# Causal attention stage: four output products in one bank and one step, early projections in the values' bank, and the loop's release awaited at its top

## The chip, the cores and the metric

The kernel runs on one core of a Trainium2 chip, as one program with one instruction stream per engine: TensorE (PE; its weight loads are listed as PEld), VectorE (DVE), ScalarE (ACT), GpSimd (POOL) and SyncE (SP, which issues most DMAs). Engines wait for each other through semaphores. The metric is the device time of one execution in microseconds (us), smaller is better. All data are fp32.

## What is computed

Four sequences of 512 tokens with 128 features go through four sublayers, each followed by a residual sum and a LayerNorm:

```python
x = L0_attn_x                                   # (4, 512, 128)
x = _layernorm(x + _L0_attn_ref(x, ...))        # retention, 16 heads, gated
x = _layernorm(x + _L0_ffn_ref(x, ...))         # two layers of window attention + GEGLU
x = _layernorm(x + _L1_attn_ref(x, ...))        # causal attention, 16 heads of 8
x = _layernorm(x + _L1_ffn_ref(x, ...))         # ternary-weight gated MLP
```

The change is in the third sublayer and in the loop around all four:

```python
k, q = _layernorm(k, kln_g, kln_b), _layernorm(q, qln_g, qln_b)      # per head of 8
dot = jnp.einsum('bihd,bjhd->bhij', q * scale, k * scale)
att = jax.nn.softmax(jnp.where(causal, -jnp.inf, dot), axis=-1)
out = jnp.einsum('bhij,bjhd->bihd', att, v).reshape(B, T, E)
return jnp.einsum('bte,fe->btf', out, Wo) + bo
```

## The kernel before

A hardware loop runs two iterations, and each takes two sequences (b = 0 and 1, eight tiles of 128 tokens, g = 4b + t) through all four sublayers. Within an iteration every engine runs its own straight list of instructions, written by hand; only semaphores order one engine against another.

**The causal stage.** `causal()` exists once per engine and is paced by a table of 30 steps. A unit u (0 to 7) is four heads of one sequence and takes three steps. In a step PE runs `first_pass` (two fills of scores into a pair of banks each, L707, and their masks, L694), from which DVE takes row maxima (L1202), and, four steps later, `second_pass` (the scores again, transposed and with the maximum already inside, L726), of which ACT takes the exponential (L1529). `values` (L740) then sums into bank 7. Banks 0 to 5 rotate as three pairs among the fills. **Bank 6** holds everything else in turn, and each taker waits until the former content has been copied out: the transposes of one unit's queries and keys (`q_strips`, `k_strips`, `shifted_strips`, all recorded as L382 by a helper, copied out by ACT at L1331), the transposes of the head outputs (`head_outputs`, `gather`), the transposes of the second sequence's features (`features3(1)`, step 1), the projections of its four tiles (`project(4)` to `project(7)`, L657, steps 1 to 4), and the four output products of sequence 0 (`finish`, L761, one at the end of each of steps 19 to 22). A unit ends with DVE's maxima being turned into the `negmax` rows (L1213), so that instruction comes once in three steps.

**The finish of sequence 0.** After `gather` in step 18, `finish(t)` in step 19 + t multiplies tile t by the output weights into bank 6; DVE adds the residual (L1233, 128x128) in the next step, after that step's maxima, and that sum releases the bank (`z3_ready`). Two slots of `z` hold the sums for the norms.

**The loop's end.** Each engine drains, adds one to `arrived`, waits for `go`, adds one to `settle` and jumps back (`pair_end`, L290, with L853 as PE's loop line). SP sees all four arrive, adds to `go` (around L1861), sees them settle and takes the counters down for the next iteration.

Of the kernel before, what the change touches and what calls it, by code (L numbers as in the profile page):

```python
# [21 lines left out]
P = 128  # L22
S = 512
NT = 4
# [41 lines left out]
def build(nc, x, wts, rows, consts, out):  # L66
    with ExitStack() as ctx:
# [46 lines left out]
        def c_(name):  # L114
# [56 lines left out]
                    ("oS", 512), ("oN", G * D), ("cen", 1024), ("sq", 512), ("z", 256), ("ss", 32), ("t", 128),  # L171
# [9 lines left out]
        z3 = a3["z"].rearrange("p (i d) -> p i d", i=2)  # L181
# [148 lines left out]
        FINISH_AT = {GATHER_AT + 1 + g: g for g in range(NT)}  # L330
        FINISHED_AT = {s + 1: g for s, g in FINISH_AT.items()}
# [47 lines left out]
        def _(pe):  # L379
# [271 lines left out]
            def causal():  # L651
# [105 lines left out]
                def finish(g, bank=None):  # L757
                    b, t = divmod(g, NT)
                    pe.wait_ge(oNT_ready, b + 1)
                    bank = take(pe, ("wo3", g), [(z3_ready, g + 1)], bank=bank)  # L760
                    pe.matmul(bank[:, 0:P], hT[:, b, tile(t)], w_("wo3"), start=True, stop=True).then_inc(pe_wo3, 1)  # L761
# [11 lines left out]
                for s in range(END):  # L773
# [30 lines left out]
                for g in range(NT, G):  # L804
                    finish(g)
# [47 lines left out]
            with pe.Fori(0, 2) as it:  # L853
                retention()
# [7 lines left out]
                pair_end(pe, it)  # L862
# [3 lines left out]
        def _(dve):  # L866
# [287 lines left out]
            def causal():  # L1154
# [73 lines left out]
                def finish(g):  # L1228
                    dve.wait_ge(pe_wo3, g + 1)
                    dve.wait_ge(xb3_ready, 1)  # L1230
                    if g >= 2:
                        dve.wait_ge(xM_ready, 2 * G + g - 1)
                    dve.tensor_tensor(z3[:, g % 2, :], held(("wo3", g))[:, 0:P], xi[:, g, :], ALU.add)\  # L1233
                        .then_inc(z3_ready, 1)
                    dve.wait_ge(z3_ready, g + 1)
                    norm_stats(LN3 + g, [z3[:, g % 2, :]])
                    if g % NT:
                        norm_apply(LN3 + g - 1, xM[:, g - 1, :], z3[:, (g - 1) % 2, :]).then_inc(xM_ready, 1)
# [10 lines left out]
                for s in range(END):  # L1249
# [10 lines left out]
                    for g in LOW_AT.get(s, ()):  # L1260
                        low(g)
                    if s in FINISHED_AT:
                        finish(FINISHED_AT[s])
                    if s == NORMED3_AT:
                        norm_apply(LN3 + NT - 1, xM[:, NT - 1, :], z3[:, (NT - 1) % 2, :]).then_inc(xM_ready, 1)
# [5 lines left out]
                for g in range(NT, G):  # L1271
                    finish(g)
                norm_apply(LN3 + G - 1, xM[:, G - 1, :], z3[:, (G - 1) % 2, :]).then_inc(xM_ready, 1)
# [43 lines left out]
            with dve.Fori(0, 2) as it:  # L1317
                retention()
# [6 lines left out]
                pair_end(dve, it)  # L1325
# [3 lines left out]
        def _(act):  # L1329
# [145 lines left out]
            def causal():  # L1475
# [70 lines left out]
                for s in range(END):  # L1546
                    if s == FEATURES3_AT:
                        features(3, 1)
                    if s in PROJECT_AT:
                        projected(PROJECT_AT[s])  # L1550
# [424 lines left out]
```

## Time and profile before

| | |
|---|---|
| device time, three runs | 1075.64, 1075.51, 1070.86 us (median 1075.51) |
| the profiled execution | 1070.83 us, of which 1069.1 us are the span of the records |
| PE busy | 890.9 us (83%) |
| DVE, ACT, POOL busy | 661.4, 489.6, 477.7 us |
| the chain that ended last | PE 54%, DVE 27%, POOL 7%, ACT 5%, issue 5% |

Busy time is the time in which an engine had an instruction under way; the chain is followed back from the last instruction, at each step to what released it. The granted clock (PEclk) is the share of full speed that TensorE was given: 1.00 is 2.4 GHz, 0.50 is 1.2 GHz. Times in the rows are us from the start of the span unless they are marked ns.

### The profile page before, as it was taken

What the parts mean: (1) busy time and instruction counts of PE and PEld (TensorE: products, weight loads), DVE (VectorE), ACT (ScalarE), POOL (GpSimd) and SP (SyncE); (2) the same over time, 40 slices, a digit from 0 to 9 for tenths busy, and PEclk for the clock granted to TensorE, in tenths of its full rate; (3) what the DMA queues carried; (4) which work ended last, traced back from release to release, by engine and by line L of the source; (5) the groups of instructions that cost most, each with busy time, mean ns of one, the idle gap of its engine ahead of it and who ended that gap; (6) DMA issues with size and microseconds to landing.
All of it is one profiled execution on the core that took longest, in us unless ns stands there. A gap on an engine that the chain in (4) does not pass through costs nothing.

```text
span 1069.1 us, 19050 instructions
## 1 busy us (share of the span) xinstructions
PE 890.9 (83%) x6808; PEld 541.6 (51%) x6808; DVE 661.4 (62%) x1696; ACT 489.6 (46%) x1010; POOL 477.7 (45%) x501
## 2 busy tenths in 40 slices
PE   6867998799847887899887679987998478879998
PEld 3544666466634444444545447664666334444445
DVE  5888794689675664340258878856886755643302
ACT  4114764566434563542141157645764345635421
POOL 4677881488431322210156678814884304212101
PEclk9998999999976697799989989999999666977999
DMA  9101010111000000000000011001100000000000
GB/s 362 45 2 31 17 26 2 23 25 27 2 0 1 1 2 1 1 1 20 18 6 2 2 31 26 17 1 31 27 16 2 0 1 1 2 1 1 1 20 21
DMA packets 11636, 21.67 MB, mean 20 GB/s; under 512 B 1424, under 2 KB 6928, under 8 KB 11024
## 3 DMA queue, kind: packets, MB, share of 16 engines
q1 hardware_dynamic: 11248, 18.60, 5.9%
q10 hardware_dynamic: 288, 1.78, 0.4%
q8 instruction: 58, 0.95, 0.4%
q14 instruction: 42, 0.34, 0.1%
HBM read 11.87 MB, written 1.05 MB: 12 GB/s over the span
## 4 chain that ended last, share of the span: by engine, by line
PE 54%; DVE 27%; POOL 7%; ACT 5%; issue 5%; DMA 1%; POOLq 0%; SPq 0%; DVEq 0%; ACTq 0%
PE bank L822 10%; PE bank L382 9%; PE bank L740 4%; DVE arena L1202 4%; PE bank L637 3%; PE bank L812 3%; PE bank L707 2%; PE bank L726 2%; DVE arena L1050 2%; PE bank L501 2%; DVE arena L885 2%; DVE arena L943 2%; POOL arena L1696 2%; POOL arena L1704 2%; PE bank L694 2%
## 5 line engine op out<-in xcount | busy, mean ns | idle before, releaser
L382 PE MATMUL bank<-consts_sb,arena 128*128 128x128 f32 x1040 | 162.7, 299 | 109.7 <-DVE arena L893 24.5
L382 PEld LDWEIGHTS bank<-consts_sb,arena 128*128 128x128 f32 x1040 | 125.1, 152 | 182.4 <-issue 82.8
L1331 ACT ACTIVATE arena<-bank 128x512 f32<-128x512 f32 (+2 forms) x300 | 145.7, 559 | 150.9 <-PE bank L382 84.0
L1616 POOL TENSOR_TENSOR rstd<-vareps,neghalf 128x1 f32<-128x1 f32 x96 | 53.0, 553 | 245.6 <-DVE vareps L880 244.1
L1202 DVE TENSOR_REDUCE arena<-bank 128x2 f32<-128x1024 f32 (+3 forms) x128 | 98.1, 818 | 77.6 <-PE bank L694 77.1
L1761 POOL TENSOR_SCALAR_AFFINE_SELECT arena<-arena 128x256 f32<-128x256 f32 x128 | 51.0, 411 | 169.7 <-ACT arena L1529 166.9
L1696 POOL TENSOR_TENSOR arena<-arena,neghalf 128x16 f32<-128x16 f32 x32 | 93.1, 2908 | 64.1 <-DVE arena L1052 63.9
L822 PE MATMUL bank<-arena,weights 128*128 128x512 f32 x256 | 111.9, 594 | 1.6 <-ACT arena L1585 1.6
L501 PE MATMUL bank<-weights,x_features 128*128 128x512 f32 x192 | 99.9, 635 | 12.4 <-DVE arena L1065 6.4
L1529 ACT ACTIVATE arena<-bank 128x1024 f32<-128x1024 f32 (+1 forms) x96 | 81.6, 881 | 35.2 <-PE bank L726 34.7
L1449 ACT ACTIVATE arena<-bank,arena 128x128 f32<-128x128 f32 x256 | 69.7, 383 | 48.5 <-DVE arena L1093 48.4
L822 PEld LDWEIGHTS bank<-arena,weights 128*128 128x128 f32 x256 | 48.0, 190 | 61.0 <-issue 57.4
L1704 POOL TENSOR_TENSOR arena<-arena 128x512 f32<-128x512 f32 x56 | 71.2, 1271 | 2.2
L1585 ACT ACTIVATE arena<-bank,weights 128x512 f32<-128x512 f32 x32 | 22.0, 687 | 99.4 <-PE bank L822 99.4
L726 PE MATMUL bank<-q_strips_shifted,k_strips 32*128 32x512 f32 (+3 forms) x256 | 49.0, 473 | 17.4 <-DVE arena L1202 16.6
L740 PE MATMUL bank<-arena 128*32 128x256 f32 (+3 forms) x512 | 58.3, 560 | 3.2 <-ACT arena L1331 1.8
L1709 POOL TENSOR_TENSOR arena<-arena 128x512 f32<-128x512 f32 x56 | 58.5, 1045 | 4.4
L878 DVE BATCH_NORM_STATS2 bn<-bank 128x6 f32<-128x128 f32 x16 | 4.7, 294 | 87.4 <-PE bank L836 87.4
L1093 DVE TENSOR_REDUCE arena<-bank 128x4 f32<-128x512 f32 x64 | 41.0, 683 | 22.0 <-PE bank L577 22.0
L501 PEld LDWEIGHTS bank<-weights,x_features 128*128 128x128 f32 x192 | 33.6, 200 | 39.0 <-issue 16.6
L1665 POOL TENSOR_TENSOR arena<-arena,neghalf 128x16 f32<-128x16 f32 x16 | 48.4, 3022 | 2.5 <-DVE arena L982 2.4
L1050 DVE TENSOR_REDUCE arena<-arena 128x16 f32<-128x1024 f32 x32 | 38.8, 1213 | 17.0 <-ACT arena L1398 17.0
(169 smaller groups left out, 1652.7 us busy)
## 6 DMA issues: line engine op xcount, KB each, us to landing
arena<-arena SPq DMA_DIRECT2D x56, 130.0 KB, 2.3
weights<-wts_dram SPq DMA_DIRECT2D x1, 2824.0 KB, 19.0
weights<-wts_dram SPq DMA_DIRECT2D x1, 1817.0 KB, 13.0
weights<-wts_dram SPq DMA_DIRECT2D x1, 1561.0 KB, 9.1
arena<-x_dram SPq DMA_DIRECT2D x6, 256.0 KB, 3.0
consts_sb<-consts_dram ACTq DMA_DIRECT2D x1, 1226.5 KB, 7.1
out_dram<-x_inner SPq DMA_DIRECT2D x16, 64.0 KB, 1.5
consts_sb<-consts_dram SPq DMA_DIRECT2D x1, 768.0 KB, 4.1
```

The source lines that it names most:

```text
L382: mm = pe.transpose(bank[:, i * P:(i + 1) * P], src, ident)
L501: pe.matmul(bank[:], hT[:, b, t * P:(t + 1) * P], w_(f"qkv2_{l}")[:, 512 * j:512 * j + 512], start=True, stop=True).then_inc(done, 1)
L726: mm = pe.matmul(psum[2 * i + n][:, at:at + (NT - t) * P], kS[rows, u % 3, t * P:(t + 1) * P], qS2[rows, u % 2, t * P:S], start=(at == 0), ...
L740: mm = pe.matmul(psum[7][32 * h:32 * h + 32, t * P:S], vp[:, 4 * b + t, 4 * quad + h, :], PT3[group][:, h, at:at + (NT - t) * P], start=(t ...
L822: mm = pe.matmul(bank[:], w_(name)[:, 512 * c + k * P:512 * c + (k + 1) * P], src[:, b, c, :], start=(c == 0), stop=(c == 3))
L1050: link(dve.tensor_reduce(ss2[:, g % 2, :], sq2.rearrange("p (h d) -> p h d", d=D2), AX, ALU.add))
L1202: ins = dve.tensor_reduce(mx3[:, u % 2, t, 2 * p:2 * p + 2], scores[:, :, at:at + (t + 1) * P], AX, ALU.max)
L1331: return act.activation(dst, src, ACT.Copy)
L1449: ins = act.activation(sm2[:, g % 2, h, :], held(("S", n, c))[:, m * P:(m + 1) * P], ACT.Exp, bias=a2["nb"][:, 4 * c + m:4 * c + m + 1], s ...
L1529: act.activation(PT3[group][:, 2 * p:2 * p + 2, 0:wide], pair_view(place["B", f])[:, :, 0:wide], ACT.Exp).then_inc(E_ready, 1)
L1696: pool.tensor_tensor(rn2[:, g % 2, :], ss2[:, g % 2, :], neghalf[:].to_broadcast([P, 16]), ALU.pow).then_inc(rn_ready, 1)
L1704: pool.tensor_tensor(straight2[:, at], straight2[:, at], swapped2[:, at], ALU.add)\
```

## The change

Three edits:

1. The finish of sequence 0 becomes `finish_first()`: in step 19, between `values` and `q_strips`, all four products go into one bank 6, and one DVE sum of 128x512 (`summed_first`) takes them out after step 19's maxima. `z` gets four slots. The norms of the four tiles stay where they were, in steps 20 to 23. The finish of sequence 1 behind the stage (`finish(t)`, rotating banks) keeps its work.
2. `features3(1)` and `project(4..7)` go to bank 7 instead of 6 (`values` first uses bank 7 in step 5). The projections move to the end of their steps on PE, behind the shifted, query and key strips, and ACT's copies (`projected`) move behind its own strips likewise.
3. The wait for `go` moves from the loop's bottom to its top (`pair_begin`): engines drain, report and jump at once. For the first iteration SP adds to `go` once, behind its start-up DMA issues.

```diff
-        def pair_end(eng, it):
-            eng.drain().then_inc(arrived, 1)
+        def pair_begin(eng, it):
             eng.wait_ge(go, it + 1)
             eng.sem_inc(settle)
+
+        def pair_end(eng):
+            eng.drain().then_inc(arrived, 1)
...
-        FINISH_AT = {GATHER_AT + 1 + g: g for g in range(NT)}
-        FINISHED_AT = {s + 1: g for s, g in FINISH_AT.items()}
+        FINISH_AT = GATHER_AT + 1
+        FINISHED_AT = {FINISH_AT + 1 + g: g for g in range(NT)}
...
                 def features3(b):
-                    bank = take(pe, ("xT", 2 + b), [(xT_ready, 2 + b + 1)], bank=6)
+                    bank = take(pe, ("xT", 2 + b), [(xT_ready, 2 + b + 1)], bank=6 + b)
...
+                def finish_first():
+
+                    pe.wait_ge(oNT_ready, 1)
+                    bank = take(pe, ("wo3", 0), [(z3_ready, 1)], bank=6)
+                    for t in range(NT):
+                        mm = pe.matmul(bank[:, t * P:(t + 1) * P], hT[:, 0, tile(t)], w_("wo3"), start=True, stop=True)
+                    mm.then_inc(pe_wo3, 1)
...
-                    if s in PROJECT_AT:
-                        pe.wait_ge(xT_ready, 4)
-                        project(PROJECT_AT[s], 6)
                     if s in Q2_AT:
                         shifted_strips(Q2_AT[s])
                     second_pass(fills_b(s))
                     if s in V_AT:
                         values(*V_AT[s])
+                    if s == FINISH_AT:
+                        finish_first()
                     if s in Q_AT:
                         q_strips(Q_AT[s])
...
                     if s in K_AT:
                         k_strips(K_AT[s])
+                    if s in PROJECT_AT:
+                        pe.wait_ge(xT_ready, 4)
+                        project(PROJECT_AT[s], 7)
                     if s == GATHER_AT:
                         gather(0)
-                    if s in FINISH_AT:
-                        finish(FINISH_AT[s], 6)
...
+                def summed_first():
+
+                    dve.wait_ge(pe_wo3, 1)
                     dve.wait_ge(xb3_ready, 1)
...
+                    dve.tensor_tensor(z3[:], held(("wo3", 0))[:].rearrange("p (t d) -> p t d", t=NT), xi[:, 0:NT, :],
+                                      ALU.add).then_inc(z3_ready, 1)
...
             sp.sem_inc(xi_free)
+            sp.sem_inc(go)
             with sp.Fori(0, 2) as it:
```

PE's list in steps 19 to 21 of the causal stage, before (the strips and head outputs are the `L382` rows, each with three more behind it; `z3_ready` is given by DVE's sum, `qS_ready` by ACT's copy of the query strips, `mx_ready` by DVE's maxima):

```order
L740 MATMUL bank<-arena 32x256 x3
L382 MATMUL bank<-consts_sb,arena 128x128 [waits oNT_ready,strips_ready]
L382 MATMUL bank<-consts_sb,arena 128x128 x3
L761 MATMUL bank<-weights,x_features 128x128 [waits qS_ready,oNT_ready]
L707 MATMUL bank<-k_strips,q_strips 128x256 [waits mx_ready]
...
L382 MATMUL bank<-consts_sb,arena 128x128 [waits oS_ready,z3_ready]
L382 MATMUL bank<-consts_sb,arena 128x128 x3
L761 MATMUL bank<-weights,x_features 128x128 [waits oN_ready,oNT_ready]
L707 MATMUL bank<-k_strips,q_strips 128x512 [waits mx_ready,kS_ready,qS_ready]
...
L382 MATMUL bank<-consts_sb,arena 128x128 [waits z3_ready,negmax_ready]
```

and the same steps of PE now:

```order
L742 MATMUL bank<-arena 32x256 x3
L764 MATMUL bank<-weights,x_features 128x128 [waits oNT_ready]
L764 MATMUL bank<-weights,x_features 128x128 x3
L384 MATMUL bank<-consts_sb,arena 128x128 [waits z3_ready,strips_ready]
L384 MATMUL bank<-consts_sb,arena 128x128 x3
L709 MATMUL bank<-k_strips,q_strips 128x256 [waits mx_ready]
...
L384 MATMUL bank<-consts_sb,arena 128x128 [waits oS_ready,qS_ready]
L384 MATMUL bank<-consts_sb,arena 128x128 x3
L709 MATMUL bank<-k_strips,q_strips 128x512 [waits mx_ready,kS_ready,qS_ready]
...
L384 MATMUL bank<-consts_sb,arena 128x128 [waits oN_ready,negmax_ready]
```

The products stand once, ahead of the query strips, and the wait on `z3_ready` is at those strips alone; the head outputs of step 20 and the shifted strips of step 21 no longer wait for a sum.

PE's list in steps 1 to 3, before (`v3_ready` is ACT's copy of a projection, `kS_ready` and `qS_ready` those of strips):

```order
L382 MATMUL bank<-consts_sb,x_tokens 128x128 [waits xM_ready,kS_ready]
L382 MATMUL bank<-consts_sb,x_tokens 128x128 x3
L657 MATMUL bank<-weights,x_features 128x384 [waits xT_ready]
L382 MATMUL bank<-consts_sb,arena 128x128 [waits v3_ready,strips_ready]
...
L657 MATMUL bank<-weights,x_features 128x384 [waits qS_ready,xT_ready]
...
L657 MATMUL bank<-weights,x_features 128x384 [waits v3_ready,xT_ready]
L382 MATMUL bank<-consts_sb,arena 128x128 [waits v3_ready,negmax_ready]
```

and now:

```order
L384 MATMUL bank<-consts_sb,x_tokens 128x128 [waits xM_ready,xf_ready]
L384 MATMUL bank<-consts_sb,x_tokens 128x128 x3
L384 MATMUL bank<-consts_sb,arena 128x128 [waits kS_ready,strips_ready]
L384 MATMUL bank<-consts_sb,arena 128x128 x3
L659 MATMUL bank<-weights,x_features 128x384 [waits xT_ready]
...
L659 MATMUL bank<-weights,x_features 128x384 [waits v3_ready,xT_ready]
...
L384 MATMUL bank<-consts_sb,arena 128x128 [waits qS_ready,negmax_ready]
```

The strips wait only for other strips, the projections only for each other and for their features.

PE's list at the loop's top and bottom, before:

```order
L853 UNCONDITIONAL_BRANCH [waits consts_loaded0]
L382 MATMUL bank<-consts_sb,arena 128x128 [waits x_first0]
...
L291 REGISTER_ALU
L853 REGISTER_ALU [waits go]
L853 COMPARE_AND_BRANCH
```

and now:

```order
L862 UNCONDITIONAL_BRANCH [waits consts_loaded0]
L862 ISA
L384 MATMUL bank<-consts_sb,arena 128x128 [waits go,x_first0]
...
L862 REGISTER_ALU
L862 COMPARE_AND_BRANCH
```

The wait for `go` stands behind the jump, in front of the first matmul of an iteration, and of the first iteration too.

## Rows read from the trace of the kernel before

**Rows 1.** The page's part 4: the chain that ended last, by engine.

```profile
PE 54%; DVE 27%; POOL 7%; ACT 5%; issue 5%; DMA 1%; POOLq 0%; SPq 0%; DVEq 0%; ACTq 0%
```

**Rows 2.** Stretches: us, busy by engine with instructions, granted clock, DMA share, GB/s.

```profile
367.00:411.50 44.50, 36.78 (x354) 20.15 (x352) 27.21 (x49) 27.39 (x39) 11.32 (x28) 1.00 0.00 1
411.50:418.40 6.90, 6.19 (x30) 3.09 (x30) 2.97 (x11) 2.50 (x4) 2.05 (x5) 0.51 0.00 0
418.40:421.80 3.40, 1.22 (x10) 0.71 (x10) 2.11 (x3) 0.00 (x0) 0.00 (x0) 0.99 0.00 0
421.80:442.20 20.40, 18.59 (x112) 9.18 (x112) 8.81 (x28) 7.79 (x11) 5.51 (x13) 0.50 0.00 1
...
954.20:974.70 20.50, 18.45 (x112) 9.18 (x112) 9.04 (x28) 7.79 (x11) 5.51 (x13) 0.50 0.00 1
```

**Rows 3.** DVE's timeline: start, duration, instruction; L1213 ends a unit.

```profile
388.43 0.17 DVE L1213 TENSOR_SCALAR negmax<-arena 128x16 fp32r<-128x16 f32 x1
399.93 0.17 DVE L1213 TENSOR_SCALAR negmax<-arena 128x16 fp32r<-128x16 f32 x1
414.69 0.18 DVE L1213 TENSOR_SCALAR negmax<-arena 128x16 fp32r<-128x16 f32 x1
434.32 0.17 DVE L1213 TENSOR_SCALAR negmax<-arena 128x16 fp32r<-128x16 f32 x1
```

**Rows 4.** PE's timeline, steps 18 to 22; in brackets the wait and its releaser.

```profile
406.35 0.63 PE L382 MATMUL bank<-consts_sb,arena 128*128 128x128 f32 x4 [0.78 <-ACT k_strips L1331]
...
409.28 0.50 PE L726 MATMUL bank<-q_strips_shifted,k_strips 32*128 32x512 f32 x2 [0.82 <-DVE arena L1202]
...
411.72 0.77 PE L761 MATMUL bank<-weights,x_features 128*128 128x128 f32 x2 [0.78 <-ACT q_strips L1331]
...
418.68 0.46 PE L761 MATMUL bank<-weights,x_features 128*128 128x128 f32 x2 [0.77 <-DVE arena L1224]
...
422.52 1.09 PE L382 MATMUL bank<-consts_sb,arena 128*128 128x128 f32 x4 [2.62 <-DVE arena L1233]
...
425.92 0.80 PE L761 MATMUL bank<-weights,x_features 128*128 128x128 f32 x2
```

**Rows 5.** Four products back to back (PE timeline); a DVE sum of 128x512 (line's instructions, ns).

```profile
458.21 1.05 PE L761 MATMUL bank<-weights,x_features 128*128 128x128 f32 x8
L943 DVE TENSOR_TENSOR arena<-bank,consts_sb x64: 680/681/692, 23.5 to 602.2; 128x512 f32<-128x512 f32 x64
```

**Rows 6.** PE's and ACT's timelines, steps 1 to 5, and two stretches around them.

```profile
306.00:333.00 27.00, 15.39 (x66) 8.97 (x66) 19.68 (x52) 8.05 (x27) 7.88 (x9) 0.50 0.00 1
...
324.31 1.62 PE L657 MATMUL bank<-weights,x_features 128*128 128x384 f32 x2 [0.78 <-ACT x_features L1331]
...
326.94 1.09 PE L382 MATMUL bank<-consts_sb,arena 128*128 128x128 f32 x4 [1.01 <-ACT arena L1331]
...
339.93 1.28 ACT L1529 ACT_TABLE_LOAD   x1
...
342.39 0.38 PE L707 MATMUL bank<-k_strips,q_strips 32*128 32x256 f32 x2 [1.40 <-ACT arena L1529]
...
343.30:367.00 23.70, 21.39 (x121) 10.65 (x122) 15.27 (x40) 12.73 (x29) 10.86 (x21) 0.50 0.01 1
```

**Rows 7.** The loop's turn, by line (ns, first and last start us); PE's first work behind it.

```profile
L290 PEldq DRAIN  x2: 2200/2200/2200, 529.8 to 1062.3; - x2
L1861 SPq DRAIN  x2: 7/7/7, 535.0 to 1067.4; - x2
L853 PEldq COMPARE_BRANCH  x2: 79/1714/3348, 535.3 to 1067.7; - x2
538.78 1.94 PE L382 MATMUL bank<-consts_sb,arena 128*128 128x128 f32 x8 [6.86 <-issue]
```

**Rows 8.** The start: PE's first work, and SP's last instruction ahead of its loop.

```profile
8.63 1.99 PE L382 MATMUL bank<-consts_sb,arena 128*128 128x128 f32 x8 [8.63 <-DMA arena<-x_dram]
L1821 SPq EVENT_SEMAPHORE  x1: 17/17/17, 11.9 to 11.9; - x1
```

More of the change, by code:

```diff
@@ L755, in gather, with finish @@
                         .then_inc(pe_oN, 1)
[L757 to L761, printed above, removed]
+                def finish_first():
[4 more added lines that the diff above has]
+                    mm.then_inc(pe_wo3, 1)
+                def finish(t):
+                    pe.wait_ge(oNT_ready, 2)
+                    bank = take(pe, ("wo3", NT + t), [(z3_ready, t + 2)])
+                    pe.matmul(bank[:, 0:P], hT[:, 1, tile(t)], w_("wo3"), start=True, stop=True).then_inc(pe_wo3, 1)
                 pe.wait_ge(centred3, 1)
@@ L803, in causal @@
                 hidden(0, 3)
-                for g in range(NT, G):
-                    finish(g)
+                for t in range(NT):
+                    finish(t)
             def hidden(b, k, places=(None, None)):
@@ L853, in _ @@
             with pe.Fori(0, 2) as it:
+                pair_begin(pe, it)
                 retention()
@@ L861, in _ @@
                 mlp()
-                pair_end(pe, it)
+                pair_end(pe)
         @block.vector
@@ L1226, in weighted, with summed, normed, applied @@
                         .then_inc(oN_ready, 1)
-                def finish(g):
-                    dve.wait_ge(pe_wo3, g + 1)
+                def summed_first():
+                    dve.wait_ge(pe_wo3, 1)
                     dve.wait_ge(xb3_ready, 1)
-                    if g >= 2:
-                        dve.wait_ge(xM_ready, 2 * G + g - 1)
-                    dve.tensor_tensor(z3[:, g % 2, :], held(("wo3", g))[:, 0:P], xi[:, g, :], ALU.add)\
-                        .then_inc(z3_ready, 1)
[L1235 to L1238, printed above, removed]
+                    dve.tensor_tensor(z3[:], held(("wo3", 0))[:].rearrange("p (t d) -> p t d", t=NT), xi[:, 0:NT, :],
+                                      ALU.add).then_inc(z3_ready, 1)
+                def summed(t):
+                    dve.wait_ge(pe_wo3, t + 2)
+                    dve.wait_ge(xM_ready, 2 * G + t + 1)
+                    dve.tensor_tensor(z3[:, t, :], held(("wo3", NT + t))[:, 0:P], xi[:, NT + t, :], ALU.add)\
+                        .then_inc(z3_ready, 1)
+                def normed(g):
+                    b, t = divmod(g, NT)
+                    dve.wait_ge(z3_ready, t + 2 if b else 1)
+                    norm_stats(LN3 + g, [z3[:, t, :]])
+                    if t:
+                        applied(g - 1)
+                def applied(g):
+                    norm_apply(LN3 + g, xM[:, g, :], z3[:, g % NT, :]).then_inc(xM_ready, 1)
                 for g in range(NT):
@@ L1261, in causal @@
                         low(g)
+                    if s == FINISH_AT:
+                        summed_first()
                     if s in FINISHED_AT:
-                        finish(FINISHED_AT[s])
+                        normed(FINISHED_AT[s])
                     if s == NORMED3_AT:
-                        norm_apply(LN3 + NT - 1, xM[:, NT - 1, :], z3[:, (NT - 1) % 2, :]).then_inc(xM_ready, 1)
+                        applied(NT - 1)
                     if s in WEIGHTED_AT:
@@ L1270, in causal @@
                     hidden(k)
-                for g in range(NT, G):
-                    finish(g)
-                norm_apply(LN3 + G - 1, xM[:, G - 1, :], z3[:, (G - 1) % 2, :]).then_inc(xM_ready, 1)
+                for t in range(NT):
+                    summed(t)
+                    normed(NT + t)
+                applied(G - 1)
             def hidden(i):
@@ L1317, in _ @@
             with dve.Fori(0, 2) as it:
+                pair_begin(dve, it)
                 retention()
@@ L1560, in causal @@
                         k_strips(K_AT[s])
+                    if s in PROJECT_AT:
+                        projected(PROJECT_AT[s])
                     if s in OUT_AT:
@@ L1601, in _ @@
             with act.Fori(0, 2) as it:
+                pair_begin(act, it)
                 retention()
@@ L1787, in _ @@
             with pool.Fori(0, 2) as it:
+                pair_begin(pool, it)
                 retention()
```

12 lines of the change are left out of this document (5 added, 7 removed).

## The prediction

> **What bounds the kernel now.** I read the chain that ended last first, then the granted clock by stretches, then the causal stage's timelines of PE and DVE, then the loop's turn. The chain is PE for 54% and DVE for 27% [rows 1]: in most stages the two alternate, one waiting for what the other releases, and a wait on either is paid. In the causal stage this has a steady rhythm. A unit ends with one L1213, and an undisturbed unit takes 399.93 - 388.43 = 11.5 us. The two units with the finish of sequence 0 take 14.76 and 19.63 us [rows 3], 11.4 us more than two regular ones, once per iteration. PE's rows say why: the products stand in single file with strips and head outputs in bank 6, and each taker waits for the former content. The worst, 2.62 us, is a strip waiting for DVE's sum L1233, which DVE reaches only after that step's maxima [rows 4].
>
> The clock adds to it. From 367.0 to 411.5 PE is busy 36.78 of 44.5 us and the granted clock is 1.00. It falls to 0.51 at 411.5, after the three waits of 0.78, 0.82 and 0.78 us; returns at 418.4; falls again at 421.8, after a stretch in which PE was busy 1.22 of 3.40 us; and stays at 0.50 (1.2 GHz) for 20.4 us. The second iteration shows the same spell from 954.2 [rows 2].
>
> The base is the profiled execution, 1070.83 us (span 1069.1 and 1.7 around it). It stands beside the fastest of the three runs and 4.7 us under their median.
>
> **The finish, per iteration.** Step 19: out go the wait and the product, 0.78 + 0.77 = 1.55 [rows 4]. In come four products back to back, 1.05 [rows 5], and a wait of the query strips for DVE's sum. That wait isn't in the trace. DVE's 128x512 sum out of a bank takes 0.68 [rows 5], and a wait for ACT's copy of the same bank took 0.78 [rows 4], so I take 0.9 for sum and hand-over; 0.78 is the lower bound, and 2.62, if the sum again has to stand behind maxima, the upper. Nothing says it must: in this step DVE's maxima are over when the second pass's fill starts (that fill's 0.82 wait was for them [rows 4]), and the four products follow later. Behind the waiting strips on PE is the whole of step 20. Step 19 becomes 1.05 + 0.9 - 1.55 = 0.4 longer.
>
> Step 20: the wait 0.77 and the product 0.46 go, -1.23. Step 21: the 2.62 and a product of 0.80 go; but what is late next is DVE's maxima, on which a fill of the second pass waits 0.82 in step 19 [rows 4], so I give 0.8 back: -2.6. Step 22: a product, -0.80 (the 0.80 of step 21's row twice). Sum in serial work: 0.4 - 1.23 - 2.6 - 0.8 = -4.2. With the new wait at its upper bound it is -2.5. The wider `z` frees the sums of sequence 1 from a wait on slots; they stand in the shadow of the MLP, so I cost them at nothing, and at nothing too if that shadow were gone, since only a wait is removed.
>
> Clock: the unit of 19.63 us contains 0.77 + 0.46 + 2.62 + 0.80 + 0.80 = 5.45 of waits and products, and 19.63 - 5.45 = 14.18 against a regular 11.5. These 2.7 us are the price of the low clock, which held for 418.40 - 414.69 + 434.32 - 421.80 = 16.2 us of it [rows 2, 3]: 0.165 us per us. The gather with its 0.78 wait, the 0.82 and a wait like the third stay, so I expect the fall at 411.5 to stay. The stretch before 421.8, where PE idled 2.2 us, is what the change fills, and I take the second spell as gone: 20.4 x 0.165 = -3.4. **The finish: -4.2 - 3.4 = -7.6.** Its bounds are -2.5 (upper wait, both spells) and -9.5: the whole 11.4 goes except gather (0.63 + 0.78), products and new wait (1.95), and the spell's last 7.9 us come on top with 1.3.
>
> **The early projections, per iteration.** The waits that bank 6 caused there are 0.78 and twice 1.01 (one row stands for both), and the 1.40 of the first pass behind ACT's late exponential, which itself stood behind strips, a projection's copy and a table load of 1.28 us [rows 6]. That is 4.2. The first 0.78 and 1.01 lie where DVE is busy 19.68 of 27.0 us and PE 15.39 [rows 6]: PE would wait there for maxima instead. I take the other two, 1.01 + 1.40 = **-2.4**, with bounds 0 and -4.2. Cover: bank 7 is idle until `values` of step 5, and ACT's later copies of projections feed only `values` and statistics, which come steps later. At what end the bank is released is no issue: its former content, in the window layers, was read before step 1. The stretch 343.3 to 367.0 runs at 0.50 with PE busy 21.39 of 23.7 us [rows 6]; I leave its clock as it is.
>
> **The loop.** At the turn PE's last work ends with its drain at 529.8 + 2.2 = 532.0. The taken branch costs PE 3.35 us (the one not taken 0.08) and begins at 535.3, after `go` at 535.0; the first matmul follows 0.13 behind it, at 538.78 [rows 7]. Now the jump runs from 532.1 to 535.45, beside the drains of the others, and the first matmul starts at about 535.6: -3.2. The bound is 0 if the jump doesn't overlap. At the start, though, `go` is added behind SP's last start-up issue at 11.9, where PE had begun at 8.63 [rows 8]: +3.4, with a lower bound of 0 if a later wait swallows it. At the end nothing is gained, since SP ends last. **Together +0.2**, once per run, bounds -3.2 and +3.4.
>
> The Trainium skill ("Advanced Engine Details and Errata", Control Flow Timing) puts a compare-and-branch at about 108 ns; by that the turn would give back only 0.1 and the sum would be 1054. PE's row of 3.35 us decides against it here; the skill's "Runtime: NRT & Kernel Launch" (Instruction fetch mechanics) says that a taken branch out of the fetched pages stalls on a fetch, which agrees with a taken branch that costs forty times one not taken.
>
> **Sum.** 1070.83 + 0.2 - 2 x 2.4 - 2 x 7.6 = 1051.0. The runs' median stood 4.7 above the profiled execution; I add half of it, since I can't tell which of the two the changed kernel's time will be nearer to: **1053 us**.
>
> **Rivals.**
> - *The clock stays up through the finish, and returns earlier in the stage.* The finish gives -9.5. Of the 23.7 us at half clock behind step 5, two thirds go: 2.6 on top of B's -2.4, so -5.0. Time: 1070.83 + 0.2 - 2 x 14.5 = 1042 (1044 with half the distance to the median). For it: PE is denser in both places. Against: three waits of about 0.8 around the gather remain, and PE was 90% busy in 343.3 to 367.0 without the clock's return before its end. 0.15.
> - *Serial gain only.* The new wait and the ones left let the clock fall for as long as before, and DVE's maxima take what the early projections free: finish -4.2, projections -1. Time: 1070.83 + 0.2 - 10.4 = 1061 (1063). For it: after the fall at 421.8 the clock stayed low for 20.4 us with PE 91% busy [rows 2]. Against: the fall followed a stretch with PE 36% busy, which would be gone. The Trainium skill ("TensorE: Matmul & The Clock Gate", A second HAM failure mode) tells of small idles between matmul groups that cycle through PSUM banks and make the clock oscillate; by it the new wait on bank 6 alone would keep the spell, which is this rival. The stretch from 367.0 to 411.5, at 1.00 with waits of up to 0.82 in it, speaks against that. 0.17.
> - *Slower: the clock doesn't return at 367.* The moved projections and strips shift what PE does ahead of the return; if that leaves the clock at 0.50, the 44.5 us that ran at 1.00 [rows 2] take 14.18 / 11.5 = 1.23 times as long, +10.3 in each iteration. With the finish at -2.5 (its wait at the upper bound then too) and the projections at 0: 1070.83 + 0.2 + 2 x 7.8 = 1087; with -4.2 and -2.4, 1078. It decides from a granted clock near 0.5 in more than half of that stretch. Nothing in the profile speaks for it but that the clock's return comes late. 0.05.
> - *The jump isn't hidden* (the change doesn't do there what it says): -3.2 becomes 0, 1054 (1056). Against: nothing but PE's own drain stands ahead of the jump. 0.08.
>
> **How the numbers follow.** Forecast 0.55, clock kept 0.15, serial only 0.17, jump 0.08, slower 0.05. The forecast's own range is 1046 to 1060, from -9.5 to -5 for the finish and 0 to -4 for the projections, not all at once. For 8 in 10 it reaches to the kept clock at 1043 and to the serial case at 1066. A measurement tells 0.5%, 5.4 us. All cases but the slower one end over 0.5% under the median, the serial one with its unfavourable bounds (finish -2.5, projections 0: 1066, against the median still 0.9%) too, unless the clock costs some of it: faster 0.90, same 0.06, slower 0.04.
>
> **What would show it.** Right: the two units with the finish near 14 and 12 us instead of 14.76 and 19.63; the query strips of step 19 with a wait of about 0.9 on DVE's sum, and no wait on it in step 21; clock 1.00 from about 418 on; no wait of 1.40 ahead of step 5's fills; the first matmul at about 12.0 at the start, and 3.6 us from PE's last work to its first at the turn. Wrong: a clock of 0.5 past 420, waits on DVE's maxima of 2 us in steps 20 to 22, or a turn as long as before.

## The result, and the profile after

| | before | after |
|---|---|---|
| device time, median of ten runs each | 1072.27 us (1070.31 to 1079.11) | 1045.52 us (1036.71 to 1050.49) |
| ratio of the runs | | 0.9726, 95% interval 0.9689 to 0.9762 |
| the profiled execution, its span | 1070.83, 1069.1 us | 1044.91, 1043.2 us |
| PE busy | 890.9 us | 870.6 us |
| mean granted clock of the profiled execution | 0.903 | 0.932 |

The change makes the kernel faster by 2.74%, some 29 us of 1072. The forecast was 1053 us, 22.5 under the median of three runs shown then. The time lies 0.5 below the lower end of the forecast's own range, 1046 to 1060, and inside the wider one, 1043 to 1066; between the profiled executions, for which the sum was made, 25.9 us went where the sum had 19.8. One thing is new at first sight: PE has the same 6808 matmuls and is busy 20 us less. Time that PE saves in the same matmuls is in the main the clock's, not a wait's. One run below, of the finish alone, took 1070.39 us against 1049.88 to 1059.42 for its six others; it is left out of the ratio as a slow one.

The chain that ended last (part 4 of the page after), beside [rows 1]; the mix has hardly moved:

```profile
PE 53%; DVE 29%; POOL 7%; issue 5%; ACT 4%; DMA 1%; SPq 0%; POOLq 0%; DVEq 0%; ACTq 0%
```

**The finish.** DVE's timeline of the changed kernel, its L1223 (L1213 in [rows 3]) that ends a unit, first iteration (the first three rows) and second (the last three):

```profile
397.87 0.17 DVE L1223 TENSOR_SCALAR negmax<-arena 128x16 fp32r<-128x16 f32 x1
412.78 0.17 DVE L1223 TENSOR_SCALAR negmax<-arena 128x16 fp32r<-128x16 f32 x1
423.47 0.17 DVE L1223 TENSOR_SCALAR negmax<-arena 128x16 fp32r<-128x16 f32 x1
...
913.77 0.17 DVE L1223 TENSOR_SCALAR negmax<-arena 128x16 fp32r<-128x16 f32 x1
928.68 0.17 DVE L1223 TENSOR_SCALAR negmax<-arena 128x16 fp32r<-128x16 f32 x1
941.18 0.18 DVE L1223 TENSOR_SCALAR negmax<-arena 128x16 fp32r<-128x16 f32 x1
```

The units that took 14.76 and 19.63 us take 14.91 and 10.69, in the second iteration 14.91 and 12.50. PE's timeline of steps 19 to 22, beside [rows 4]:

```profile
407.22 0.50 PE L728 MATMUL bank<-q_strips_shifted,k_strips 32*128 32x512 f32 x2 [0.82 <-DVE arena L1212]
...
408.22 1.16 PE L764 MATMUL bank<-weights,x_features 128*128 128x128 f32 x8
410.26 0.63 PE L384 MATMUL bank<-consts_sb,arena 128*128 128x128 f32 x4 [0.88 <-DVE arena L1242]
...
412.30 0.50 PE L728 MATMUL bank<-q_strips_shifted,k_strips 32*128 32x384 f32 x4 [0.33 <-DVE arena L1212]
...
416.44 0.38 PE L728 MATMUL bank<-q_strips_shifted,k_strips 32*128 32x256 f32 x2 [0.36 <-DVE arena L1212]
...
420.13 0.50 PE L728 MATMUL bank<-q_strips_shifted,k_strips 32*128 32x512 f32 x2 [0.82 <-DVE arena L1212]
```

The new wait is 0.88 (0.9 was expected), the four products 1.16 (1.05). The waits of 0.77 and 2.62 are gone. In their place stand waits on DVE's maxima: 0.33, 0.36 and 0.82 in steps 20 to 22 (step 22 had one of 0.33 before).

**The same work, twice measured.** Stretches that hold the same instructions of PE in both kernels separate waits from clock: PE's busy time changes with the clock (four transposes take 1.09 at 0.50 and 0.63 at 1.00 [rows 2, 4]; in the finish also with the four products, which now run in one go), the rest of the stretch with the waits. First the kernel before: from the strip with the gather's wait (step 18) to the features of the MLP behind step 27, and from step 1's fills to `values` of step 5 (columns as in [rows 2]):

```profile
406.35:448.61 42.26, 34.46 (x236) 17.10 (x236) 16.92 (x46) 18.81 (x25) 11.51 (x28) 0.68 0.00 1
...
320.27:346.74 26.47, 21.01 (x109) 11.26 (x108) 15.49 (x34) 11.95 (x23) 3.87 (x7) 0.63 0.00 1
```

and the changed kernel, the first of them in both iterations, the second in the first (both cuts of the early stretch hold 0.2 to 0.3 us of a neighbour, which the difference does not show):

```profile
404.29:435.72 31.43, 25.05 (x236) 12.91 (x237) 16.72 (x43) 18.72 (x25) 11.61 (x28) 0.95 0.01 1
...
920.19:955.52 35.33, 29.33 (x237) 14.71 (x237) 16.48 (x43) 18.78 (x25) 11.71 (x28) 0.81 0.00 1
...
325.05:343.33 18.28, 16.02 (x108) 9.29 (x106) 14.59 (x29) 11.59 (x23) 3.49 (x5) 0.83 0.01 1
```

| stretch | whole | PE without work | PE busy |
|---|---|---|---|
| finish, first iteration | 42.26 to 31.43: -10.8 | 7.80 to 6.38: -1.4 | -9.4 |
| finish, second iteration | 42.26 to 35.33: -6.9 | 7.80 to 6.00: -1.8 | -5.1 |
| early projections, first iteration | 26.47 to 18.28: -8.2 | 5.46 to 2.26: -3.2 | -5.0 |

Most of the gain in these stretches is PE doing the same work at a higher clock. Stretches of the changed kernel by granted clock show where:

```profile
331.20:348.30 17.10, 11.45 (x92) 6.11 (x92) 14.77 (x37) 10.89 (x22) 2.36 (x6) 1.00 0.01 1
348.30:365.30 17.00, 15.87 (x93) 8.18 (x94) 9.12 (x22) 9.33 (x24) 8.92 (x16) 0.50 0.00 1
365.30:423.40 58.10, 48.14 (x463) 26.62 (x461) 38.15 (x76) 34.76 (x48) 16.05 (x39) 1.00 0.01 1
423.40:426.80 3.40, 2.98 (x15) 0.90 (x12) 1.95 (x10) 1.18 (x2) 2.05 (x5) 0.51 0.01 2
...
939.40:949.30 9.90, 9.13 (x58) 4.24 (x60) 3.63 (x13) 3.79 (x6) 3.70 (x9) 0.51 0.00 1
```

The fall at the gather, which I had expected to stay, is gone in this iteration, and of the long spell 3.4 us are left. In the second iteration 9.9 us of it are left (the last row), though no wait from the gather on is over 0.88, and the clock is low for 3 us from 928.6, in step 20, too. In the early steps the clock is up at 331 and stays up to 348; before, it was at 0.50 from 306 to 333 and again from 343.3 to 367.0 [rows 6].

**The early steps.** PE's waits from step 2 to step 5 after, beside [rows 6]:

```profile
332.02 0.88 PE L659 MATMUL bank<-weights,x_features 128*128 128x384 f32 x2 [0.19 <-ACT arena L1356]
...
335.04 0.63 PE L384 MATMUL bank<-consts_sb,arena 128*128 128x128 f32 x4 [0.78 <-ACT q_strips_shifted L1356]
...
338.68 0.50 PE L728 MATMUL bank<-q_strips_shifted,k_strips 32*128 32x512 f32 x2 [0.89 <-DVE arena L1212]
...
341.90 0.50 PE L728 MATMUL bank<-q_strips_shifted,k_strips 32*128 32x384 f32 x4 [0.40 <-DVE arena L1212]
```

None of them is on DVE's maxima before step 4. In the kernel before, it was DVE that waited for PE there:

```profile
328.91 1.29 DVE L1202 TENSOR_REDUCE arena<-bank 128x2 f32<-128x512 f32 x2 [4.13 <-PE bank L694]
```

Behind step 5 a wait of PE on the maxima is longer than it was (the kernel before, then the changed one):

```profile
351.13 0.58 PE L726 MATMUL bank<-q_strips_shifted,k_strips 32*128 32x256 f32 x2 [1.89 <-DVE arena L1202]
```

```profile
349.00 0.58 PE L728 MATMUL bank<-q_strips_shifted,k_strips 32*128 32x256 f32 x2 [4.09 <-DVE arena L1212]
```

So from step 1's fills to the end of the last unit ahead of the finish, before and after, PE's time without work falls by only 1.1, from 12.97 to 11.89, and PE's busy time by 6.1:

```profile
320.27:399.93 79.66, 66.69 (x481) 35.86 (x484) 48.94 (x101) 43.18 (x78) 21.17 (x43) 0.75 0.00 1
```

```profile
325.35:397.87 72.52, 60.63 (x481) 33.56 (x484) 48.93 (x101) 42.88 (x78) 21.08 (x43) 0.84 0.00 1
```

In the second iteration the changed kernel takes 73.97 there, with PE busy 62.09. The two units that end at 360.40 and 374.88 took 18.02 and 14.48; before, they took 18.11 and 14.40. The whole gain lies ahead of them.

**The loop.** By line and PE's timeline, beside [rows 7, 8]:

```profile
L862 PEldq COMPARE_BRANCH  x2: 79/1856/3632, 519.2 to 1039.0; - x2
L1889 SPq DRAIN  x2: 7/7/7, 522.4 to 1041.7; - x2
12.53 1.73 PE L384 MATMUL bank<-consts_sb,arena 128*128 128x128 f32 x7 [12.53 <-SPq L1849]
...
523.12 1.30 PE L384 MATMUL bank<-consts_sb,arena 128*128 128x128 f32 x5 [4.14 <-SPq L1889]
```

The jump runs from 519.2 to 522.8, beside SP's work up to the release at 522.4. From PE's last work to its first are 4.1 us instead of 6.9. The start is 12.53 - 8.63 = 3.9 later.

### The profile page after: what moved, and what is told of

Same layout as the page of the kernel before. It is cut to its first block, busy times and chain, and to the rows that moved or that the text cites. A ratio compares the mean times of both kernels' runs of the same rounds, so it can differ in the third digit from the quotient of the medians.

```text
span 1043.2 us, 19025 instructions
## 1 busy us (share of the span) xinstructions
PE 870.6 (83%) x6808; PEld 534.9 (51%) x6808; DVE 660.1 (63%) x1690; ACT 490.4 (47%) x1010; POOL 477.7 (46%) x501
## 3 DMA queue, kind: packets, MB, share of 16 engines
HBM read 11.87 MB, written 1.05 MB: 12 GB/s over the span
## 4 chain that ended last, share of the span: by engine, by line
PE 53%; DVE 29%; POOL 7%; issue 5%; ACT 4%; DMA 1%; SPq 0%; POOLq 0%; DVEq 0%; ACTq 0%
PE bank L831 11%; PE bank L384 9%; DVE arena L1212 4%; PE bank L742 4%; PE bank L639 3%; PE bank L821 3%; DVE arena L1060 3%; PE bank L709 2%; DVE arena L895 2%; DVE arena L953 2%; PE bank L728 2%; POOL arena L1722 2%; POOL arena L1730 2%; DVE arena L1071 2%; PE bank L503 2%
## 5 line engine op out<-in xcount | busy, mean ns | idle before, releaser
L728 PE MATMUL bank<-q_strips_shifted,k_strips 32*128 32x128 f32 (+3 forms) x256 | 45.1, 412 | 26.6 <-DVE arena L1212 26.4
L1735 POOL TENSOR_TENSOR arena<-arena 128x512 f32<-128x512 f32 x56 | 58.5, 1044 | 4.4
L742 PE MATMUL bank<-arena 128*32 128x256 f32 (+3 forms) x512 | 52.2, 508 | 3.6 <-ACT arena L1356 1.8
L1423 ACT ACTIVATE arena<-bank 128x512 f32<-128x512 f32 x64 | 37.8, 611 | 26.1 <-PE bank L503 25.3
```

What stands on the lines that cost most here:

```text
L728: mm = pe.matmul(psum[2 * i + n][:, at:at + (NT - t) * P], kS[rows, u % 3, t * P:(t + 1) * P], qS2[rows, u % 2, t * P:S], start=(at == 0), ...
L742: mm = pe.matmul(psum[7][32 * h:32 * h + 32, t * P:S], vp[:, 4 * b + t, 4 * quad + h, :], PT3[group][:, h, at:at + (NT - t) * P], start=(t ...
L1735: pool.tensor_tensor(qk2[:, g % 2, at].rearrange("p (h d) -> p h d", d=D2), straight2[:, at].rearrange("p (h d) -> p h d", d=D2), rn2[:, g ...
```

## Experiments

The theory after the two traces: waits are a small part of the gain; what they set is how long the clock stays low, and that is where the time goes. Its rival is the sum of the prediction, with its waits at their own price. All ratios are to the kernel before; 1% is 10.7 us.

**One part at a time.** The first part alone, the second alone, the third alone; and the whole change with the first release moved to the head of SP's list.

```diff
         def _(sp):
+            sp.sem_inc(go)
...
             sp.sem_inc(xi_free)
-            sp.sem_inc(go)
```

> The kernel before with the first part alone: four products of sequence 0 in one bank and step. Forecast: -4.2 serial and -3.4 clock per iteration, -15 us in all. Reading of the changed kernel's trace: -11 and -7, so -18. Rival (serial gain only, the low-clock spell behind step 21 stays): -8. What tells them apart beside the time: the unit that took 19.63 us, near 10.7 to 12.5 with the clock kept, near 16 with the spell.

> The kernel before with the second part alone: second sequence's features and projections in bank 7, projections behind the strips. Forecast: -2.4 per iteration, -5 us in all, as DVE's maxima take half of what the waits free. Rival, from the changed kernel's trace: all five waits of bank 6 come off and the clock returns earlier, -5.7 to -7.1 per iteration, -11 to -14 in all.

> The kernel before with the third part alone: the release awaited at the loop's top. Forecast: start +3.4, turn -3.2, together +0.2. Rival, from the changed kernel's trace: the start costs +4 to +5 and the turn gives -2.7, together +1.5 to +2.5. If the jump were not hidden: +3.4 to +5.

> The changed kernel with SP's first add to the release moved ahead of all its start-up DMA issues. If the start's delay is the wait for that add: first matmul back at about 8.7 us and 4 to 5 us less than the changed kernel, ratio to the kernel before about 0.968. If the delay is swallowed later: no difference to the changed kernel, 0.973.

| kernel | ratio, 95% interval | us of 1072 |
|---|---|---|
| finish alone | 0.9844 (0.9811 to 0.9877) | -16.7 |
| early projections alone | 0.9858 (0.9824 to 0.9892) | -15.2 |
| loop alone | 1.0037 (1.0010 to 1.0064) | +4.0 |
| the sum of the three | 0.9739 | -28.0 |
| whole change | 0.9726 (0.9689 to 0.9762) | -29.4 |
| whole change, release given first | 0.9679 (0.9644 to 0.9714) | -34.4 |

The parts add up within their intervals. The finish gave, within its interval, what the forecast had (-15.2), the early projections three times as much (-4.8), and the loop lost time by itself. The stretch of the early steps with that part alone, to be laid beside the 26.47 us above:

```profile
323.04:341.04 18.00, 15.77 (x105) 9.27 (x104) 14.28 (x29) 11.58 (x23) 3.20 (x5) 0.83 0.01 1
```

Its 18.00 us, with PE busy 15.77, are those of the whole change (17.98 and 15.72 from the fills on), so nothing of it is owed to the other parts. With the loop alone PE starts at 12.38, with the whole change and the release first at 9.09:

```profile
12.38 1.94 PE L384 MATMUL bank<-consts_sb,arena 128*128 128x128 f32 x8 [12.38 <-SPq L1828]
```

```profile
9.09 1.12 PE L384 MATMUL bank<-consts_sb,arena 128*128 128x128 f32 x4 [9.09 <-DMA arena<-x_dram]
```

The start's delay was the wait for SP's add. The version without it beats the change by 5 us in the ratios, though the two intervals overlap; that the start is 3.4 earlier is seen in the rows.

**Bank or order.** The second part in halves, on the kernel before: bank 7 with the projections in their old place ahead of the strips; and the new order with bank 6 (ACT's copies move with it).

```diff
-                    bank = take(pe, ("xT", 2 + b), [(xT_ready, 2 + b + 1)], bank=6)
+                    bank = take(pe, ("xT", 2 + b), [(xT_ready, 2 + b + 1)], bank=6 + b)
...
-                        project(PROJECT_AT[s], 6)
+                        project(PROJECT_AT[s], 7)
```

```diff
-                    if s in PROJECT_AT:
-                        pe.wait_ge(xT_ready, 4)
-                        project(PROJECT_AT[s], 6)
                     if s in Q2_AT:
...
                         k_strips(K_AT[s])
+                    if s in PROJECT_AT:
+                        pe.wait_ge(xT_ready, 4)
+                        project(PROJECT_AT[s], 6)
```

> The kernel before with the second sequence's features and projections in bank 7, but in their old places ahead of the strips. If the bank is what counts: the strips' two waits of 1.01 and the 0.28 go, the projection's 0.78 and the 1.40 behind ACT's late exponential stay: -2.3 per iteration and -5 us in all, without an earlier clock. If most of the second part's -15 us is the earlier clock that denser work brings: more than half of it stays, -8 or more.

> The kernel before with the projections behind the strips on PE and ACT, but still in bank 6. If the order is what counts (the 0.78 behind the features' copy, the two 1.01 and the 1.40 are hidden by strips that come first, and a wait of about 0.8 for the strips' copy appears ahead of each projection): -1.5 to -3 per iteration, -3 to -6 us. If bank and order are both needed for the clock: 0 to -3.

The bank alone gave 0.9927 (0.9903 to 0.9952), -7.8 us; the order alone 1.0008 (0.9981 to 1.0034), nothing. Together they are -15.2. PE's timeline with the bank alone keeps three waits,

```profile
329.11 1.62 PE L657 MATMUL bank<-weights,x_features 128*128 128x384 f32 x2 [0.78 <-ACT x_features L1331]
...
337.43 0.63 PE L382 MATMUL bank<-consts_sb,arena 128*128 128x128 f32 x4 [1.06 <-ACT q_strips_shifted L1331]
...
343.15 0.39 PE L707 MATMUL bank<-k_strips,q_strips 32*128 32x256 f32 x2 [1.15 <-ACT arena L1529]
```

and with the order alone the shared bank makes new ones, up to 1.30, ahead of the projections:

```profile
323.92 1.09 PE L382 MATMUL bank<-consts_sb,arena 128*128 128x128 f32 x4 [0.78 <-ACT x_features L1331]
325.78 1.62 PE L657 MATMUL bank<-weights,x_features 128*128 128x384 f32 x2 [0.78 <-ACT q_strips L1331]
...
333.59 0.88 PE L657 MATMUL bank<-weights,x_features 128*128 128x384 f32 x2 [0.78 <-ACT k_strips L1331]
...
339.23 1.24 PE L657 MATMUL bank<-weights,x_features 128*128 128x384 f32 x2 [1.30 <-ACT q_strips L1331]
```

With the order alone PE's busy time from step 1's fills to the end of the last unit ahead of the finish fell from 66.69 to 63.84, but its time without work rose from 12.97 to 15.08: the clock's gain was paid for in waits. The order needs the second bank to be worth anything, and the bank is worth twice as much with it.

**A wait put back in step 21.** The changed kernel, with PE made to stand ahead of the shifted strips until DVE has taken the step's maxima.

```diff
+                    if s == FINISH_AT + 2:
+                        pe.wait_ge(mx_ready, 2 * s + 2)
                     if s in Q2_AT:
                         shifted_strips(Q2_AT[s])
```

> The changed kernel with a wait put back into step 21: PE stands ahead of the shifted strips until DVE has taken that step's maxima, as it stood before for DVE's sum. Serial price: 1.5 to 2.6 per iteration, +3 to +5 us. If it was that idle stretch that brought the low clock, the spell of 10 to 20 us at 0.50 comes back in both iterations on top: +10 to +14 us, and the unit of step 21 at 16 us or more. If the clock falls by other causes: +3 to +5 and a unit of 13 to 14 us.

Measured 0.9828 (0.9796 to 0.9861), 1.0% or 11 us over the changed kernel: what was expected with the spell, and more than twice the two waits of 2.34 (there is one in each iteration). PE's timeline and the stretch behind it:

```profile
416.64 1.12 PE L384 MATMUL bank<-consts_sb,arena 128*128 128x128 f32 x4 [2.34 <-DVE arena L1214]
```

```profile
416.10:436.00 19.90, 18.27 (x116) 8.37 (x116) 8.10 (x25) 8.57 (x12) 5.49 (x13) 0.50 0.01 1
```

The 2.34 us of wait are followed by 20 us at 0.50, as in [rows 2] behind the 2.62. The unit of step 21 took 15.06 us (16.17 in the second iteration) against 10.69 and 12.50. The stretches of the finish took 37.92 and 38.87 us against 31.43 and 35.33, and PE's busy time in them 30.96 and 31.70 against 25.05 and 29.33: of the 10.0 us, 8.3 are the same work done more slowly. One idle stretch of that length brings the long spell in the first iteration, and no products or sums are needed for it. It isn't the only thing that does: the second iteration of the changed kernel has 9.9 us at 0.51 without such a stretch.

**Single early waits put back.** The changed kernel with the projection of step 1 alone ahead of the strips again; and with those of steps 3 and 4 alone. ACT's copies move with them.

```diff
                     if s == FEATURES3_AT:
                         features3(1)
+                    if s in (1,):
+                        pe.wait_ge(xT_ready, 4)
+                        project(PROJECT_AT[s], 7)
...
-                    if s in PROJECT_AT:
+                    if s in PROJECT_AT and s not in (1,):
```

> The changed kernel with the first projection (step 1) back ahead of the query strips, on PE and ACT, still in bank 7: its wait of 0.78 behind the features' copy returns. Forecast's reading (the waits of steps 1 and 2 only cover waits on DVE's maxima): no difference to the changed kernel, 0.973. Rival (each wait costs itself and delays the clock's return): +0.8 and +1 to +2 of clock per iteration, +4 to +6 us, 0.977 to 0.978.

> The changed kernel with the last two projections (steps 3 and 4) back ahead of the strips, on PE and ACT, still in bank 7: ACT's copies and its table load stand ahead of the first exponential again. Forecast's reading (the late waits are the part's whole worth, -2.4): up to +2.4 per iteration, +3 to +5 us, 0.976 to 0.978. Rival (ACT's order counts only together with a low clock): 0 to +1, 0.973 to 0.974.

0.9817 (0.9797 to 0.9838) and 0.9803 (0.9761 to 0.9846): 10 and 8 us over the changed kernel (by the intervals 5 to 14 and 2 to 14), at their middle more than either theory had. With the first alone, one wait of 0.78 per iteration came back:

```profile
329.16 1.62 PE L659 MATMUL bank<-weights,x_features 128*128 128x384 f32 x2 [0.78 <-ACT x_features L1359]
```

and the clock, up at 335 instead of 331, was low again from 348 to 355, for part of 362 to 372, and from 372 to 383. The changed kernel had it low from 348 to 365 and at 1.00 from then on:

```profile
335.00:348.00 13.00, 9.14 (x76) 5.03 (x74) 11.06 (x27) 9.38 (x16) 2.35 (x6) 1.00 0.00 1
348.00:355.30 7.30, 5.02 (x38) 2.83 (x38) 3.93 (x8) 2.08 (x7) 3.46 (x6) 0.53 0.01 2
362.00:372.00 10.00, 8.21 (x66) 4.00 (x66) 5.46 (x12) 4.67 (x8) 2.65 (x7) 0.83 0.00 0
372.00:383.00 11.00, 10.58 (x56) 5.37 (x56) 4.96 (x12) 4.99 (x7) 2.34 (x6) 0.53 0.01 2
```

Its third to fifth units took 16.51, 17.27 and 13.51 us against 18.02, 14.48 and 11.49: 3.3 us more, far behind the wait. From step 1's fills to the end of the last unit ahead of the finish this run took 77.33 us, with PE busy 62.49; that is 4.8 over the changed kernel's 72.52, of which 1.9 is busy time and 2.9 time without work. The longest of the waits that the changed kernel has not is `values` waiting for POOL:

```profile
362.30 1.94 PE L742 MATMUL bank<-arena 128*32 128x512 f32 x8 [2.10 <-POOL arena L1792]
```

In the second iteration the stretch took 77.88 against 73.97, with 1.1 more busy time and 2.8 more without work. So here most of the loss is time without work, the larger part of it in other waits than the one put back, and the smaller part of the loss is the clock's. Why those other waits open was not found. With the last two alone, the waits that came back are those that the bank alone had kept:

```profile
336.28 0.63 PE L384 MATMUL bank<-consts_sb,arena 128*128 128x128 f32 x4 [1.06 <-ACT q_strips_shifted L1359]
...
342.00 0.58 PE L709 MATMUL bank<-k_strips,q_strips 32*128 32x256 f32 x2 [1.15 <-ACT arena L1557]
```

There the same stretch took 76.99 and 79.13 us in the two iterations, 4.5 and 5.2 more, with PE busy 64.41 and 67.13: 3.8 and 5.0 of it are busy time, the clock's. Its runs scatter from 1046.42 to 1059.17, so the fastest of them are among the changed kernel's. The theory holds for the stall and for these two, and for the first projection only in part.

**Strips first.** With the release given first, the query strips of step 19 ahead of the products, so that no strip waits for DVE's sum.

```diff
+                    if s in Q_AT:
+                        q_strips(Q_AT[s])
                     if s == FINISH_AT:
                         finish_first()
-                    if s in Q_AT:
-                        q_strips(Q_AT[s])
```

> The changed kernel with the release given first and, in step 19, the query strips ahead of the four products, so that the next taker of bank 6 is step 20's head outputs. The products then wait for ACT's copy of the strips (0.8) and no strip waits for DVE's sum: serial 0 to -0.9 per iteration against the version with the release given first alone, ratio to the kernel before 0.966 to 0.968. If the sum then ends late, a wait ahead of step 20's head outputs: no gain or +1.

0.9675 (0.9637 to 0.9713) against 0.9679: no difference that can be told. One wait is exchanged for another, 0.78 on ACT's copy for 0.88 on DVE's sum:

```profile
410.60 1.88 PE L764 MATMUL bank<-weights,x_features 128*128 128x128 f32 x8 [0.78 <-ACT q_strips L1356]
```

**The turn by itself.** The third part alone on the kernel before, with the release given first.

```diff
         def _(sp):
+            sp.sem_inc(go)
```

> The kernel before with the third part alone and SP's first add ahead of all its start-up DMA issues. If the third part alone lost 4 us by the start (4.7) against 2.7 from the turn: start back to within 0.5 of the kernel before and -2 to -3 us, ratio 0.997 to 0.998. If the turn's gain is taken back by the clock behind it: 1.000.

1.0014 (0.9995 to 1.0034). The start was back (first matmul at 8.70) and PE's pause at the turn was 4.00 instead of 6.86, but the whole was no faster. In the profiled execution the 2.9 us stand against a lower clock elsewhere, 0.895 in the mean against 0.903 in the kernel before; 7 of its 12 runs had 0.896 or less, and 1 of the 17 of the kernel before beside them. That the turn alone is worth its 2.9 us is seen in the rows and not in the time.

## Why the prediction went as it did

- **The forecast as a whole** had the sign, and 1053 for 1045.5. It had -19.8 for the profiled execution; -25.9 came. Half of the distance between the profiled execution and the median of three was added on top; ten runs put the median of the kernel before 3 us lower, so that addition pointed the wrong way. The step that failed is the term of the early projections; the finish hides errors that cancel in the sum.
- **The early projections failed**: "I take the other two, 1.01 + 1.40 = -2.4". That part alone gave 7.6 per iteration. Two things were wrong in it. The waits of steps 1 and 2 were held to cover waits on DVE's maxima ("PE would wait there for maxima instead"), from the busy shares of 306 to 333; but there DVE waited 4.13 us for PE, and after the change no fill waits for a maximum before step 4. The waits up to `values` of step 5 fell by 3.2, inside the bounds of 0 and -4.2, and 2.2 of it came back behind step 5, so that only 1.1 stayed. The larger error is a term that isn't in the sum: a higher clock ahead of step 5, where the clock stood at 0.50 until 333. PE's busy time for the same work fell by 5.0 up to step 5 and by 6.1 and 4.6 up to the finish. "I leave its clock as it is" was said of 343.3 to 367.0, and there it did no harm: the half clock shrank from 23.7 to 17.0 us, but the units of that time took as long as before.
- **The finish came out right in size by errors that cancel, which is luck.** Forecast -7.6 per iteration, measured -16.7 / 2 = -8.4 alone. The "-4.2 serial" is -2.5 of waits and -1.8 of products. The products gave that (2.83 to 1.16), but only 1.4 to 1.8 of wait is seen to go: in steps 20 to 22 more waits on DVE's maxima return than the single 0.8 that was given back. PE's busy time, without the products' 1.7, fell by 7.7 in the first iteration and 3.5 in the second, where the clock's term had 3.4. Its price of 0.165 us per us at half clock was worked out as a remainder behind waits, against a regular unit that has 1.50 us of waits on maxima where the slow one has 0.33. From the same-work stretches, the first iteration lost about 24 us of low clock (granted 0.68 of 42.26 us, then 0.95 of 31.43) and 9.4 of busy time, by estimate 0.39 us per us with the products and 0.32 without. The bound of -9.5 adds up to -9.3 from its own terms.
- **That the spell would go** when the idle stretch went was right in the first iteration, and the stall in step 21 shows that such a stretch is enough to bring it. In the second iteration half of the spell, 9.9 of 20.4 us, stayed without it, so what brings that part is open. That the fall at the gather would stay was wrong in the first iteration of the profiled execution; in the second the clock fell for 3 us at that place.
- **The new wait** of 0.9 was right, at 0.88, and so was it that DVE's sum would not stand behind maxima there.
- **The loop** was to be +0.2 and was +4.0 alone (interval +1.1 to +6.9). The start cost 3.9 where 3.4 was forecast; the turn gave 2.7 where 3.2 was forecast, as the jump itself took 3.63 and ended after the release. In the profiled execution of the loop alone the two make +1.2 (start 3.75 later, pause 4.30 instead of 6.86), and it was 0.9 over the kernel before. The rest of the 4.0 goes with the clock: 6 of its 12 runs had a mean granted clock of 0.896 or less, and 2 of the 17 of the kernel before beside them; why is open. PE's taken branch took 3.63 us, the one not taken 0.08. That agrees again with a stalled fetch, as the Trainium skill's "Runtime: NRT & Kernel Launch" (Instruction fetch mechanics) has it; no run shows the fetch itself.
- **The rivals.** The outcome lies between the forecast and the rival in which the clock stays up (1042 to 1044), and half of its mechanism is what happened: the clock stayed up through the finish, in the first iteration nearly throughout. Its other half, less low clock behind step 5, came too (17.0 us instead of 23.7) and gave no time; the gain lay ahead of step 5, where no rival had it. The rival with serial gains only falls with the stretches above. The slower one did not come: the clock returned by 365. The wait of 0.88 in step 19 did not bring the clock down in the first iteration, in 58 us at 1.00; in the second the clock fell twice behind waits of 0.88 and less. The Trainium skill's "TensorE: Matmul & The Clock Gate" (A second HAM failure mode) tells of small idles between groups that make the clock oscillate. The trace agrees in the second iteration and not in the first.

What stays open: why the same program runs from 1036.71 to 1050.49. Its mean granted clock goes from 0.942 to 0.921 over these same runs, so the time goes with the clock; what makes one execution fall where another does not wasn't found. The two iterations of one execution also differ: the second unit takes 9.31 us in one and 10.68 in the other; with the release given first it is the other way round.

## What to carry to other kernels

Before pricing a wait, look at the granted clock around it: the same instructions' busy time in a stretch before and after tells the clock's share, and here it was more than the waits'. Ask which engine waits for which there, not which is busy: one row of DVE waiting for PE would have answered what the busy shares did not. Follow a gain to the end of its stage, since a wait further on can take part of it back. Where waits cluster in a stretch at half clock, price the change as a whole: here the second bank alone gave half, the new order alone nothing, and one of the waits put back cost several times its own length. A wait that is moved to a loop's top also stands ahead of the first iteration, so give its first release before anything else.

## What was not expected of the hardware

One wait of 2.34 us in step 21 brought 20 us at half clock in the first iteration and 11 us in all, most of it in matmuls that took longer for the same work. One wait of 0.78 us per iteration, put back in step 1, cost 5 to 14 us in all, about half of it in other waits that opened far behind it. The clock alone doesn't tell what a change is worth: with the new order alone it was higher (0.913 against 0.903 in the profiled executions) and the time the same.
